# A state-space and mixture-of-experts block: loop written out, expert tables and one-hots on both row halves

## The chip, the cores and the metric

The kernel runs on one core of a Trainium2 chip. The metric is the device time of one execution in microseconds (us).

## The reference

One transformer block on x of shape (4, 1024, 128). First x + mixer(layernorm(x)), a state-space mixer in chunks of 64 positions; then x + ffn(layernorm(x)). The change touches the feed-forward part alone, two layers of a Kronecker mixture of experts:

```python
def kmoe(x_flat, W_router, A, B, scale, bias, ...):
    logits = x_flat @ W_router.T               # 64 experts
    vals, idx = jax.lax.top_k(logits, 2)
    probs = jax.nn.softmax(vals, axis=-1)
    Ag, Bg = A[idx], B[idx]                    # the chosen experts' tables
    Y = jnp.einsum('nkoi,nij,nkpj->nkop', Ag, xs, Bg)
    return jnp.einsum('nkop,nk->nop', Y, probs) * scale + bias
```

Eight positions make one token of 1024 values (32 x 32). The up layer has A and B of 64 x 32 for each of 64 experts, the down layer of 32 x 64; a gelu stands between them. All is in float32.

## The kernel before

The 4096 positions are worked in 8 segments of 512. A segment holds 64 tokens of the feed-forward part. The kernel is written by hand for each engine, with semaphores; the order of the work on an engine is the order of its calls. A pass i does the mixer of segment i and the feed-forward part of segment j = i - 1, the two interleaved. `passes` (L282) runs pass 0 (mixer alone), then a hardware loop over passes 1 to 7 (`eng.Fori`), then pass 8 (feed-forward alone). Each engine has its own loop, and no barrier stands at its back edge.

Choosing experts is done by matmuls. VectorE finds the two best experts of each token (`top2`, L589) and builds `hot`, 64 tokens x 2 x 64 experts, as one-hots; later the same times the probabilities (`weighted`, L605). TensorE turns each against the identity (`turned_hot`, L1162), two matmuls into 64 partitions of a bank, and VectorE copies that to `hot_u` or `hot_d` (L603, L617). `tab` holds the tables of the up layer on partitions 0 to 63 and of the down layer on 64 to 127, one expert on a partition; `hot_u` is zero in the lower rows and `hot_d` in the upper ones, so that a contraction over all 128 rows sees its own layer.

`choose` (L1170) then multiplies, for each of the 8 columns ("slots") of a group g, a slice of `tab` (the stationary operand) with `hot_u` or `hot_d` (64 columns) into one PSUM bank of 64 x 8 columns. The up layer uses four matmuls a column, each 32 output rows, at the four column positions of the array (rows of A with the weighted one-hots, rows of B with the plain ones); the down layer uses two of 64 output rows. Each layer has 8 groups, and four banks take turns (`SEL_BANKS`); group g from the fifth on waits until ScalarE has emptied the bank. ScalarE's `chosen` (L495, L499) copies each group to `wx`, one eviction of 128 x 512. A float32 matmul stands in the profile as two matmul records with a weight load each: 256 for half an up choice (4 groups), 256 for a whole down choice.

The order on TensorE in a pass (`one_pass`, L1286): `up_choose` of groups 0 to 3; transposes of the normed segment and the input projections; `up_choose` of groups 4 to 7; `up` products mixed with the mixer's work; `down_router`; `down_choose`; `down_first`, `down_second`, the mixer's scores and updates; six matmuls of ones that only keep the engine busy (L1115); the mixer's outputs and projection; the second norm; the router of the next feed-forward part and its two `turned_hot`. On ScalarE (L528) `chosen` of groups 0 to 3 stands ahead of `turned_rows` (the copy to `xnT`, L432), and groups 4 to 7 stand behind the gates (L445). In `down_choose` (L1245) the weighted one-hots are turned ahead of the third group and waited for ahead of the fourth.

Of the kernel before, what the change touches and what calls it, by code (L numbers as in the profile page):

```python
# [37 lines left out]
P = 128  # L38
# [44 lines left out]
def block_kernel(nc, x, first_weights, th_w2, w_out, w_up, bias_up, bias_down, expert_tables, w_down,  # L83
                 out, x1_scratch, x2_scratch):
    ctx = ExitStack()
    with ctx:
        def sb(name, shape, dt=FP32):
            return ctx.enter_context(nc.sbuf_tensor(name, shape, dt))
# [20 lines left out]
        wup = sb("wup", [P, RPT, E])  # L109


        tab = sb("tab", [P, F1, E])
        wdn = sb("wdn", [P, F2, E])
        bias_u = sb("bias_u", [P, F2])
        bias_d = sb("bias_d", [P, D2])
# [166 lines left out]
        def passes(eng, one_pass):  # L282


            one_pass(0, True, False)
            with eng.Fori(1, NSEG) as i:
                one_pass(i, True, True)
            one_pass(NSEG, False, True)

        @block.sync  # L290
        def _(sp):
            sp.dma_start(xin[:], x[0:SEG, :].rearrange("(c p) d -> p c d", p=P)).then_inc(s["x_in"], 16)
            sp.dma_start(early[:], first_weights).then_inc(s["early"], 16)
            for dst, src in ((w2[:], th_w2), (wout[:], w_out), (wup[:], w_up), *((bias_u[t * F1:(t + 1) * F1], bias_up) for t in range(2)),
                             *((bias_d[t * D1:(t + 1) * D1], bias_down) for t in range(4))):
                sp.dma_start(dst, src).then_inc(s["weights"], 16)
            sp.dma_start(tab[:], expert_tables).then_inc(s["tables"], 16)
            for t in range(2):
                sp.dma_start(wdn[t * F1:(t + 1) * F1], w_down).then_inc(s["tables"], 16)
            def ssm(i):  # L300
# [278 lines left out]
        def _(dve):  # L579
# [6 lines left out]
            dve.wait_ge(s["consts"], 8)  # L586
            dve.wait_ge(s["selfs"], 12)

            def top2(step, i, layer, logits, hot_rows, hot_ps):  # L589

                hot_made, hot_turned, hot_in, diff = (s[n] for n in (
                    ("up_hot", "up_hot_ps", "up_hot_in", "diff"),
                    ("dn_hot", "dn_hot_ps", "dn_hot_in", "ddiff"))[layer])
                apart(dve)
                step(V.max(top[:], logits))
                apart(dve)
                step(V.max_index(topi[:], top[:], logits))
                step(V.tensor_copy(topf[:], topi[:, 0:2]))
                V.tensor_tensor(hot[:], experts[:].unsqueeze(1).to_broadcast([TOK, 2, E]),
                                topf[:].unsqueeze(2).to_broadcast([TOK, 2, E]), ALU.is_equal).then_inc(hot_made, 1)  # L600
                V.tensor_tensor(pr[:, 0:1], top[:, 1:2], top[:, 0:1], ALU.subtract).then_inc(diff, 1)
                dve.wait_ge(hot_turned, i * 2 + 1)
                V.tensor_copy((hot_u, hot_d)[layer][hot_rows, 0].rearrange("p k n -> p (k n)"), hot_ps).then_inc(hot_in, 1)  # L603

            def weighted(step, i, layer, hot_rows, hot_ps):  # L605
                pexp, probs, scale, hot_turned, hot_in = (
                    (s["pexp"], s["probs"], scale_u, s["up_hot_ps"], s["up_hot_in"]),
                    (s["dpexp"], s["dprobs"], scale_d, s["dn_hot_ps"], s["dn_hot_in"]))[layer]
                dve.wait_ge(pexp, i + 1)
                step(V.tensor_scalar(pr[:, 2:3], pr[:, 1:2], 1.0, None, ALU.add))  # L610
                step(V.reciprocal(pr[:, 4:5], pr[:, 2:3]))
                step(V.tensor_tensor(pr[:, 5:6], pr[:, 4:5], pr[:, 1:2], ALU.mult))
                step(V.tensor_scalar(pr[:, 4:6], pr[:, 4:6], scale[0:TOK, 0:1], None, ALU.mult))
                V.tensor_tensor(hot[:], hot[:], pr[:, 4:6].unsqueeze(2).to_broadcast([TOK, 2, E]), ALU.mult)\
                    .then_inc(probs, 1)
                dve.wait_ge(hot_turned, i * 2 + 2)
                V.tensor_copy((hot_u, hot_d)[layer][hot_rows, 1].rearrange("p k n -> p (k n)"), hot_ps).then_inc(hot_in, 1)  # L617

            def reduce_angle(step, ang_, k_):

# [25 lines left out]
            def first_norm(step, i, first):  # L646

                dve.wait_ge(s["x_in"], i * 16 + 16)
                V.tensor_scalar(xpre[:, :, 0:TAPS - 1], xpre[:, :, SEG:], flags[:, bass.ds(i, 1)], None, ALU.mult)\
                    .then_inc(s["tails"], 1)  # L650
                layernorm_stats(step, xin, "var1", i)
                dve.wait_ge(s["rstd1"], i + 1)
                if not first:

                    dve.wait_ge(s["scr"], i * 32)
                for c in range(TILES):
                    V.tensor_scalar(xn[:, c], xin[:, c], mv[:, c, 0:1], rstd[:, c:c + 1], ALU.subtract, ALU.mult)\
                        .then_inc(s["xn1"], 1)
                if first:

                    for whole in (sel[:], xs[:, 0], hot_u[E:], hot_d[0:E], fdec[:]):
                        V.memset(whole, 0.0).then_inc(s["zeros"], 1)
                    V.tensor_tensor_scan(experts[:], ones[0:TOK, 0:E], ones[0:TOK, 0:E], -1.0, ALU.mult, ALU.add)\
                        .then_inc(s["zeros"], 1)
                    dve.wait_ge(s["zeros"], 9)
                    dve.wait_ge(s["weights"], 16 * 9)
                    for q in range(2):
                        V.tensor_scalar(wout[:, q], wout[:, q], nw[:, q:q + 1], None, ALU.mult).then_inc(s["scaled"], 1)
# [269 lines left out]

            def up_router(step, i):
                dve.wait_ge(s["lg_ps"], i + 1)  # L940
                top2(step, i, 0, bank[3][0:TOK, 0:E], slice(0, E), bank[1][0:E, 128:128 + 2 * TOK])
                weighted(step, i, 0, slice(0, E), bank[1][0:E, 256:256 + 2 * TOK])
                step.done()

            def down_router(j):
                step = Steps(dve, s["fv"], j, 7)
                dve.wait_ge(s["lgd_ps"], j + 1)
                top2(step, j, 1, bank[4][0:TOK, 0:E], slice(E, 2 * E), bank[5][E:2 * E, 0:2 * TOK])
                weighted(step, j, 1, slice(E, 2 * E), bank[5][E:2 * E, 128:128 + 2 * TOK])
                step.done()  # L950

            def results(j):
# [52 lines left out]
        def _(pe):  # L1005
# [156 lines left out]
            def turned_hot(ready, made, turned_ps, ps):  # L1162

                pe.wait_ge(s[made], ready)
                apart(pe)
                for k in range(2):
                    ins = mm(ps[:, k * TOK:(k + 1) * TOK], hot[:, k], ident[0:TOK, 0:TOK])
                ins.then_inc(s[turned_ps], 1)

            def choose(j, layer, g, ops):  # L1170

                ps = bank[SEL_BANKS[layer][g % 4]]
                if g >= 4:
                    pe.wait_ge(s["w_in"], j * 2 * NSEL + layer * NSEL + g - 3)
                    apart(pe)
                for at_, op in enumerate(ops):
                    cols = slice(at_ * TOK, (at_ + 1) * TOK)
                    for n in range(2):
                        tokens_ = slice(n * HALF, (n + 1) * HALF)
                        if layer == 0:  # L1180
                            mm(ps[n * F1:n * F1 + D1, cols], tab[:, op, 0:D1], hot_u[:, 1, :, tokens_])
                            ins = mm(ps[n * F1 + D1:(n + 1) * F1, cols], tab[:, op, D1:], hot_u[:, 0, n])
                        else:
                            ins = mm(ps[n * F1:(n + 1) * F1, cols], tab[:, op],
                                     hot_d[:, 1, :, tokens_] if op < D1 else hot_d[:, 0, n])
                ins.then_inc(s["sel_ps"], 1)

            def up_choose(j, groups):
                if groups[0] == 0:
                    pe.wait_ge(s["tables"], 16 * 3)  # L1190
                    pe.wait_ge(s["out_sb"], j)
                    pe.wait_ge(s["up_hot_in"], j * 2 + 2)
                    apart(pe)
                for g in groups:
                    choose(j, 0, g, range(g * SLOTS, (g + 1) * SLOTS))

            def up_first(j, g):
                if g == 0:
# [44 lines left out]
                ins.then_inc(s["lgd_ps"], 1)  # L1243

            def down_choose(j):  # L1245
                turned_hot(j + 1, "dn_hot", "dn_hot_ps", bank[5][E:2 * E])
                pe.wait_ge(s["dn_hot_in"], j * 2 + 1)
                apart(pe)
                for n, g in enumerate(DOWN_ORDER):
                    if n == 2:  # L1250
                        turned_hot(j + 1, "dprobs", "dn_hot_ps", bank[5][E:2 * E, 2 * TOK:])
                    if n == 3:
                        pe.wait_ge(s["dn_hot_in"], j * 2 + 2)
                        apart(pe)
                    choose(j, 1, n, range(g * SLOTS, (g + 1) * SLOTS))

            def down_first(j, g):
                if g == 0:
# [27 lines left out]
            def one_pass(i, ssm_part, ffn_part):  # L1286
# [42 lines left out]
                if ssm_part:  # L1329
                    kept_busy(6)  # L1330
                    outputs(i, 0)
                    outputs(i, 1)
                    projected(i)
                    second_norm(i)
                    up_router(i)
                    turned_hot(i + 1, "up_hot", "up_hot_ps", bank[1][0:E, 128:128 + 2 * TOK])
                    turned_hot(i + 1, "probs", "up_hot_ps", bank[1][0:E, 256:256 + 2 * TOK])

            passes(pe, one_pass)

# [67 lines left out]
```

## Time and profile before

| | |
|---|---|
| median of 3 runs | 1144.48 us (1129.45 to 1149.17) |
| the profiled execution | 1138.64 us |
| its span | 1136.4 us |
| TensorE matmuls (PE) | 810.1 us busy, 71%, x18256 |
| TensorE weight loads (PEld) | 641.7 us busy, 56%, x18256 |
| VectorE (DVE) | 556.8 us busy, 49%, x1371 |
| ScalarE (ACT) | 364.1 us busy, 32%, x512 |
| mean granted TensorE clock | 0.753 of full |

The span is the time between the first and the last instruction that the profiler recorded; the execution's own time is 2.2 us longer. PE is the matmuls and PEld the weight loads, which overlap. PEclk is the granted clock of TensorE as a share of 2.4 GHz; it has two levels, 1.2 and 2.4 GHz. "issue" as the reason of an idle time means that the profile shows nothing that the engine waited for. An engine name with q (PEq, PEldq, DVEq) is that engine's sequencer, SPq a DMA queue's issue. Most of TensorE's rows carry line 1008, the helper `mm`, and line 1016, the helper `transposes`, so the tiles' names tell the stage: `hot_u,tab` is the up choice, `hot_d,tab` the down choice, `ident,hot` the turned one-hots, `ident,xn` the transposes of the normed segment, `wx,xh` and `wx,hs` the up and down products, `wx,t` the second products.

### The profile page before, as it was taken

What the parts mean: (1) busy time and instruction counts of PE and PEld (TensorE: products, weight loads), DVE (VectorE), ACT (ScalarE), POOL (GpSimd) and SP (SyncE); (2) the same over time, 40 slices, a digit from 0 to 9 for tenths busy, and PEclk for the clock granted to TensorE, in tenths of its full rate; (3) what the DMA queues carried; (4) which work ended last, traced back from release to release, by engine and by line L of the source; (5) the groups of instructions that cost most, each with busy time, mean ns of one, the idle gap of its engine ahead of it and who ended that gap; (6) DMA issues with size and microseconds to landing.
All of it is one profiled execution on the core that took longest, in us unless ns stands there. A gap on an engine that the chain in (4) does not pass through costs nothing.

```text
span 1136.4 us, 40897 instructions
## 1 busy us (share of the span) xinstructions
PE 810.1 (71%) x18256; PEld 641.7 (56%) x18256; DVE 556.8 (49%) x1371; ACT 364.1 (32%) x512; POOL 36.4 (3%) x56
## 2 busy tenths in 40 slices
PE   4156787757877588766788578884888758777576
PEld 2145557645666457564576455764567545666565
DVE  5862556536463286523665245552555535554101
ACT  3200654015530256003550054400653005530333
POOL 1000000010000000000000000000000010000000
PEclk9565879758896689757896587865869757988688
DMA  6101010021000210011100201002010020000200
GB/s 193 31 1 39 11 39 4 3 58 27 16 4 2 58 40 4 3 29 31 39 4 3 49 11 39 4 2 54 11 34 4 3 58 19 24 4 1 58 3 12
DMA packets 71121, 29.14 MB, mean 26 GB/s; under 512 B 53344, under 2 KB 66320, under 8 KB 70672
## 3 DMA queue, kind: packets, MB, share of 16 engines
q1 hardware_dynamic: 70928, 26.28, 10.2%
q8 instruction: 156, 2.56, 0.9%
q14 instruction: 37, 0.30, 0.1%
HBM read 11.59 MB, written 6.29 MB: 16 GB/s over the span
## 4 chain that ended last, share of the span: by engine, by line
PE 58%; DVE 14%; issue 14%; ACT 11%; POOL 2%; DVEq 0%; ACTq 0%; POOLq 0%
PE bank L1008 56%; ACT wx L499 3%; PE bank L1016 2%; ACT t L508 2%; DVE x L927 1%; DVE xn L936 1%; ACT t L516 1%; POOL rstd L409 1%; POOL rstd L413 1%; DVE cv L703 1%; DVE stats L628 1%; DVE arena L862 1%; DVE tmp L915 1%; DVE arena L774 1%; ACT L454 1%
## 5 line engine op out<-in xcount | busy, mean ns | idle before, releaser
L499 ACT ACTIVATE wx<-bank 128x512 f32<-128x512 f32 x128 | 125.9, 1088 | 97.2 <-PE bank L1008 97.0
L1008 PE MATMUL bank<-hot_u,tab 128*32 128x64 f32 x4096 | 80.0, 247 | 41.9 <-issue 40.7
L1008 PEld LDWEIGHTS bank<-hot_u,tab 128*32 128x32 f32 x4096 | 74.7, 129 | 51.5 <-issue 51.5
L1008 PE MATMUL bank<-arena 64*32 64x64 f32 (+2 forms) x1792 | 67.5, 309 | 41.8 <-issue 20.1
L1008 PEld LDWEIGHTS bank<-wx,t 128*32 128x32 f32 (+1 forms) x2048 | 58.9, 149 | 65.3 <-issue 64.9
L485 ACT ACTIVATE arena<-arena 128x512 f32<-128x512 f32 x16 | 10.1, 630 | 249.9 <-DVE arena L916 249.9
L1008 PEld LDWEIGHTS bank<-arena 64*32 64x32 f32 (+2 forms) x1792 | 58.2, 177 | 52.3 <-issue 51.1
L1008 PE MATMUL bank<-wx,t 128*32 128x32 f32 (+1 forms) x2048 | 66.9, 238 | 18.6 <-issue 11.2
L508 ACT ACTIVATE t<-bank,im_row 128x512 f32<-128x512 f32 x64 | 40.5, 683 | 100.4 <-PE bank L1008 100.4
L1008 PE MATMUL bank<-hot_d,tab 128*64 128x64 f32 x2048 | 65.7, 227 | 3.8 <-DVE hot_d L603 3.8
L1008 PEld LDWEIGHTS bank<-hot_d,tab 128*64 128x64 f32 x2048 | 63.6, 142 | 5.3 <-issue 4.7
L1008 PE MATMUL bank<-wx,xh 32*64 32x64 f32 x2048 | 48.2, 258 | 25.4 <-ACT t L508 14.7
L1008 PE MATMUL bank<-arena,ss 32*64 32x64 f32 x1024 | 65.6, 313 | 0.0
L1008 PE MATMUL bank<-wdn,hs 64*32 64x64 f32 x2048 | 60.8, 218 | 6.6 <-ACT hs L521 6.6
L1008 PEld LDWEIGHTS bank<-arena,ss 32*64 32x64 f32 x1024 | 62.7, 212 | 4.3 <-issue 4.3
L1008 PEld LDWEIGHTS bank<-wdn,hs 64*32 64x32 f32 x2048 | 60.0, 135 | 7.1 <-issue 7.1
L1008 PEld LDWEIGHTS bank<-wx,xh 32*64 32x64 f32 x2048 | 43.5, 168 | 31.2 <-issue 31.2
L1008 PE MATMUL bank<-xnT,early 128*128 128x512 f32 (+1 forms) x96 | 52.3, 688 | 9.0 <-ACT xnT L432 9.0
L1016 PE MATMUL bank<-ident,xn 128*128 128x128 f32 x64 | 14.6, 370 | 61.4 <-DVE xn L936 52.1
L1008 PE MATMUL bank<-bias_u,ident 128*128 128x512 f32 x64 | 52.5, 914 | 5.2 <-ACT hs L521 5.2
L1008 PE MATMUL bank<-keep,ones 128*128 128x512 f32 x96 | 55.5, 739 | 0.0
L1008 PE MATMUL bank<-wx,hs 64*64 64x32 f32 x2048 | 38.8, 225 | 23.3 <-issue 13.3
(191 smaller groups left out, 1180.0 us busy)
## 6 DMA issues: line engine op xcount, KB each, us to landing
arena<-cv SPq DMA_DIRECT2D x128, 64.0 KB, 2.0
xin<-in_L_attn_x SPq DMA_DIRECT2D x9, 256.0 KB, 2.9
tab<-in_expert_tables SPq DMA_DIRECT2D x1, 2048.0 KB, 9.3
wdn<-in_w_down SPq DMA_DIRECT2D x2, 1024.0 KB, 15.2
x_scratch<-x SPq DMA_DIRECT2D x8, 256.0 KB, 2.4
x_scratch<-xn SPq DMA_DIRECT2D x8, 256.0 KB, 2.3
xh<-x_scratch SPq DMA_DIRECT2D x16, 128.0 KB, 2.7
res<-x_scratch SPq DMA_DIRECT2D x32, 64.0 KB, 2.4
```

What stands on the lines that cost most here:

```text
L409: alone(G.tensor_tensor(rstd[:], mv[:, :, 0], minus_half[:], ALU.pow), s["rms"], i + 1)
L413: alone(G.tensor_tensor(rstd[:], mv[:, :, 1], minus_half[:], ALU.pow), s["rstd2"], i + 1)
L454: A.activation(dts[:, 4, :], dts[:, 3, :], ACT.Ln).then_inc(s["softln"], 1)
L499: A.activation(wx[:, :, g * SLOTS:(g + 1) * SLOTS].rearrange("p n o -> p o n"), bank[SEL_BANKS[layer][n % 4]][:].rearrange("p (o n) -> p o ...
L508: A.activation(t12[:, t], bank[4 + t][:], ACT.Identity, scale=im_row[:, 0:1]).then_inc(s["t1_in"], 1)
L516: A.activation(t12[:, t], bank[4 + t][:], ACT.Copy).then_inc(s["t2_in"], 1)
L628: ins = V.bn_stats(stats[:, c], src[:, c])
L703: ins = V.scalar_tensor_tensor(cv[:, ORDER[a]], xpre[:, ORDER[a], k:k + SEG], cw[:, ORDER[a], k:k + 1], cv[:, ORDER[a]], ALU.mult, ALU.add)
L774: V.tensor_tensor(xd[:, q].rearrange("p c (h n) -> p c h n", h=2), bank[(3, 0)[q]][:].rearrange("p (c h n) -> p c h n", c=TILES, h=2), dtx ...
L862: V.tensor_tensor(gs[:, h], bank[(3, 0, 1, 2)[h]][:].rearrange("p (c n) -> p c n", n=P), causal_ok[:, :].unsqueeze(1).to_broadcast([P, TIL ...
L1008: return T.matmul(o, l, r, start=start, stop=stop)
L1016: ins = T.transpose(dst[:, c * P:(c + 1) * P], src[:, c * P:(c + 1) * P], ident[:])
```

## The change

The loop over passes becomes a Python loop: all nine passes stand in the program, and i is a constant in each. `tab` gets a layer axis, and both layers' tables are loaded to partitions 0 to 63 and again to 64 to 127. `turned_hot` issues its two matmuls twice, once for each half of the partitions, and the copies write all of `hot_u` and `hot_d`; two memsets go. `choose` takes two groups at a time: for each column it works one group from rows 0 to 63 and the next group from rows 64 to 127, into two banks, column by column in turn. The waits for both banks stand ahead of the pair, and both groups' last columns stand at its end. In `down_choose` the wait for the weighted one-hots now stands ahead of the third group. ScalarE's part is as before.

```diff
-        tab = sb("tab", [P, F1, E])
+        tab = sb("tab", [P, 2, F1, E])
...
         def passes(eng, one_pass):
-            one_pass(0, True, False)
-            with eng.Fori(1, NSEG) as i:
-                one_pass(i, True, True)
-            one_pass(NSEG, False, True)
+            for i in range(NSEG + 1):
+                one_pass(i, i < NSEG, i > 0)
...
-            sp.dma_start(tab[:], expert_tables).then_inc(s["tables"], 16)
+            for layer in range(2):
+                for half in range(2):
+                    sp.dma_start(tab[half * E:(half + 1) * E, layer],
+                                 expert_tables[layer * E:(layer + 1) * E]).then_inc(s["tables"], 16)
...
-                V.tensor_copy((hot_u, hot_d)[layer][hot_rows, 0].rearrange("p k n -> p (k n)"), hot_ps).then_inc(hot_in, 1)
+                V.tensor_copy((hot_u, hot_d)[layer][:, 0].rearrange("p k n -> p (k n)"), hot_ps).then_inc(hot_in, 1)
...
-                    for whole in (sel[:], xs[:, 0], hot_u[E:], hot_d[0:E], fdec[:]):
+                    for whole in (sel[:], xs[:, 0], fdec[:]):
...
-                for k in range(2):
-                    ins = mm(ps[:, k * TOK:(k + 1) * TOK], hot[:, k], ident[0:TOK, 0:TOK])
+                for half in range(2):
+                    for k in range(2):
+                        ins = mm(ps[half * E:(half + 1) * E, k * TOK:(k + 1) * TOK], hot[:, k], ident[0:TOK, 0:TOK])
                 ins.then_inc(s[turned_ps], 1)
 
-            def choose(j, layer, g, ops):
-
-                ps = bank[SEL_BANKS[layer][g % 4]]
-                if g >= 4:
-                    pe.wait_ge(s["w_in"], j * 2 * NSEL + layer * NSEL + g - 3)
-                    apart(pe)
-                for at_, op in enumerate(ops):
+            def choose(j, layer, n, groups):
+
+                for half in range(2):
+                    if n + half >= 4:
+                        pe.wait_ge(s["w_in"], j * 2 * NSEL + layer * NSEL + n + half - 3)
+                        apart(pe)
+                for at_ in range(SLOTS):
                     cols = slice(at_ * TOK, (at_ + 1) * TOK)
-                    for n in range(2):
-                        tokens_ = slice(n * HALF, (n + 1) * HALF)
-                        if layer == 0:
-                            mm(ps[n * F1:n * F1 + D1, cols], tab[:, op, 0:D1], hot_u[:, 1, :, tokens_])
-                            ins = mm(ps[n * F1 + D1:(n + 1) * F1, cols], tab[:, op, D1:], hot_u[:, 0, n])
-                        else:
-                            ins = mm(ps[n * F1:(n + 1) * F1, cols], tab[:, op],
-                                     hot_d[:, 1, :, tokens_] if op < D1 else hot_d[:, 0, n])
-                ins.then_inc(s["sel_ps"], 1)
+                    for half in range(2):
+                        ps = bank[SEL_BANKS[layer][(n + half) % 4]]
+                        rows_ = slice(half * E, (half + 1) * E)
+                        op = groups[half] * SLOTS + at_
+                        for t in range(2):
+                            tokens_ = slice(t * HALF, (t + 1) * HALF)
+                            if layer == 0:
+                                mm(ps[t * F1:t * F1 + D1, cols], tab[rows_, 0, op, 0:D1], hot_u[rows_, 1, :, tokens_])
+                                ins = mm(ps[t * F1 + D1:(t + 1) * F1, cols], tab[rows_, 0, op, D1:],
+                                         hot_u[rows_, 0, t])
+                            else:
+                                ins = mm(ps[t * F1:(t + 1) * F1, cols], tab[rows_, 1, op],
+                                         hot_d[rows_, 1, :, tokens_] if op < D1 else hot_d[rows_, 0, t])
+                        if at_ == SLOTS - 1:
+                            ins.then_inc(s["sel_ps"], 1)
...
-                for n, g in enumerate(DOWN_ORDER):
+                for n in range(0, NSEL, 2):
                     if n == 2:
-                        turned_hot(j + 1, "dprobs", "dn_hot_ps", bank[5][E:2 * E, 2 * TOK:])
-                    if n == 3:
+                        turned_hot(j + 1, "dprobs", "dn_hot_ps", bank[5][:, 2 * TOK:])
                         pe.wait_ge(s["dn_hot_in"], j * 2 + 2)
                         apart(pe)
-                    choose(j, 1, n, range(g * SLOTS, (g + 1) * SLOTS))
+                    choose(j, 1, n, DOWN_ORDER[n:n + 2])
```

## Rows read from the trace of the kernel before

**Rows 1.** Page: GB/s in 40 slices; instruction queue; chain by engine.
```profile
GB/s 193 31 1 39 11 39 4 3 58 27 16 4 2 58 40 4 3 29 31 39 4 3 49 11 39 4 2 54 11 34 4 3 58 19 24 4 1 58 3 12
...
q8 instruction: 156, 2.56, 0.9%
...
PE 58%; DVE 14%; issue 14%; ACT 11%; POOL 2%; DVEq 0%; ACTq 0%; POOLq 0%
```

**Rows 2.** Timeline, TensorE, last pass: start, us, what, idle before it.
```profile
1072.20 1.99 PE L1008 MATMUL bank<-hot_u,tab 128*32 128x64 f32 x127 [1.55 <-issue]
1075.76 0.87 PE L1008 MATMUL bank<-hot_u,tab 128*32 128x64 f32 x45 [1.57 <-issue]
```

**Rows 3.** Branch of TensorE at L286: duration in ns min/median/max.
```profile
L286 PEldq COMPARE_BRANCH  x7: 76/3742/4190, 246.7 to 1062.3; - x7
```

**Rows 4.** Timeline, TensorE, start of pass 1, 115.5 to 137 us.
```profile
116.09 0.66 PE L1008 MATMUL bank<-ident,hot 64*64 64x64 f32 x4 [1.48 <-DVE hot L614]
117.21 6.06 PE L1008 MATMUL bank<-hot_u,tab 128*32 128x64 f32 x256 [0.47 <-DVE hot_u L617]
123.21 0.66 PE L1016 MATMUL bank<-ident,xn 128*128 128x128 f32 x4
...
131.22 3.25 PE L1008 MATMUL bank<-hot_u,tab 128*32 128x64 f32 x210
135.96 0.87 PE L1008 MATMUL bank<-hot_u,tab 128*32 128x64 f32 x46 [1.49 <-issue]
```

**Rows 5.** Timeline, TensorE, start of pass 2, 246 to 258.6 us.
```profile
246.56 0.66 PE L1008 MATMUL bank<-ident,hot 64*64 64x64 f32 x4 [1.48 <-DVE hot L614]
250.55 5.68 PE L1008 MATMUL bank<-hot_u,tab 128*32 128x64 f32 x240 [3.33 <-issue]
...
257.97 0.66 PE L1016 MATMUL bank<-ident,xn 128*128 128x128 f32 x4
```

**Rows 6.** Timeline, TensorE, start of pass 7, 925.7 to 942.5 us.
```profile
929.15 0.66 PE L1008 MATMUL bank<-ident,hot 64*64 64x64 f32 x4 [1.48 <-DVE hot L614]
...
940.13 0.66 PE L1016 MATMUL bank<-ident,xn 128*128 128x128 f32 x4
```

**Rows 7.** Timeline, ScalarE, 112 to 142 us.
```profile
122.21 2.16 ACT L499 ACTIVATE wx<-bank 128x512 f32<-128x512 f32 x2 [0.23 <-PE bank L1008]
124.18 0.62 ACT L432 ACTIVATE xnT<-bank 128x512 f32<-128x512 f32 x1
...
134.13 3.81 ACT L499 ACTIVATE wx<-bank 128x512 f32<-128x512 f32 x4
```

**Rows 8.** Timeline, all engines, down choice of pass 1.
```profile
178.35 2.02 ACT L499 ACTIVATE wx<-bank 128x512 f32<-128x512 f32 x2 [1.92 <-PE bank L1008]
...
179.18 0.44 PE L1008 MATMUL bank<-ident,hot 64*64 64x64 f32 x4
...
179.55 5.82 PE L1008 MATMUL bank<-hot_d,tab 128*64 128x64 f32 x192
...
180.75 5.74 ACT L499 ACTIVATE wx<-bank 128x512 f32<-128x512 f32 x6 [0.38 <-PE bank L1008]
...
186.63 2.27 PE L1008 MATMUL bank<-wx,hs 64*64 64x32 f32 x128 [1.26 <-ACT wx L499]
```

**Rows 9.** Windows: busy us (x instructions) by engine, then PEclk, DMA share, GB/s.
```profile
177.10:185.40 8.30, 8.21 (x260) 7.96 (x260) 6.38 (x14) 6.66 (x7) 0.00 (x0) 1.00 0.02 5
186.60:200.60 14.00, 10.51 (x516) 8.88 (x516) 6.03 (x13) 2.17 (x4) 0.00 (x0) 1.00 0.02 5
728.70:745.30 16.60, 13.40 (x514) 11.72 (x514) 5.59 (x13) 2.17 (x4) 0.00 (x0) 0.72 0.02 4
817.80:846.60 28.80, 25.95 (x407) 17.09 (x407) 14.62 (x27) 13.56 (x20) 1.04 (x1) 0.59 0.15 38
956.70:981.10 24.40, 20.30 (x407) 13.39 (x407) 13.67 (x26) 13.26 (x19) 1.04 (x1) 0.79 0.18 45
```

**Rows 10.** Groups of instructions by form: busy us, mean ns, idle before.
```profile
L1008 PE MATMUL bank<-ident,hot 64*64 64x64 f32 x128 | 17.8, 278 | 31.4 <-DVE hot L599 19.6 <-DVE hot L614 11.8
```

More of the change, by code:

```diff
@@ L587, in _, with top2 @@
             dve.wait_ge(s["selfs"], 12)
-            def top2(step, i, layer, logits, hot_rows, hot_ps):
+            def top2(step, i, layer, logits, hot_ps):
                 hot_made, hot_turned, hot_in, diff = (s[n] for n in (
@@ L602, in top2, with weighted @@
                 dve.wait_ge(hot_turned, i * 2 + 1)
-                V.tensor_copy((hot_u, hot_d)[layer][hot_rows, 0].rearrange("p k n -> p (k n)"), hot_ps).then_inc(hot_in, 1)
-            def weighted(step, i, layer, hot_rows, hot_ps):
+                V.tensor_copy((hot_u, hot_d)[layer][:, 0].rearrange("p k n -> p (k n)"), hot_ps).then_inc(hot_in, 1)
+            def weighted(step, i, layer, hot_ps):
                 pexp, probs, scale, hot_turned, hot_in = (
@@ L616, in weighted @@
                 dve.wait_ge(hot_turned, i * 2 + 2)
-                V.tensor_copy((hot_u, hot_d)[layer][hot_rows, 1].rearrange("p k n -> p (k n)"), hot_ps).then_inc(hot_in, 1)
+                V.tensor_copy((hot_u, hot_d)[layer][:, 1].rearrange("p k n -> p (k n)"), hot_ps).then_inc(hot_in, 1)
             def reduce_angle(step, ang_, k_):
@@ L664, in first_norm @@
                         .then_inc(s["zeros"], 1)
-                    dve.wait_ge(s["zeros"], 9)
+                    dve.wait_ge(s["zeros"], 7)
                     dve.wait_ge(s["weights"], 16 * 9)
@@ L940, in up_router @@
                 dve.wait_ge(s["lg_ps"], i + 1)
-                top2(step, i, 0, bank[3][0:TOK, 0:E], slice(0, E), bank[1][0:E, 128:128 + 2 * TOK])
-                weighted(step, i, 0, slice(0, E), bank[1][0:E, 256:256 + 2 * TOK])
+                top2(step, i, 0, bank[3][0:TOK, 0:E], bank[1][:, 128:128 + 2 * TOK])
+                weighted(step, i, 0, bank[1][:, 256:256 + 2 * TOK])
                 step.done()
@@ L947, in down_router @@
                 dve.wait_ge(s["lgd_ps"], j + 1)
-                top2(step, j, 1, bank[4][0:TOK, 0:E], slice(E, 2 * E), bank[5][E:2 * E, 0:2 * TOK])
-                weighted(step, j, 1, slice(E, 2 * E), bank[5][E:2 * E, 128:128 + 2 * TOK])
+                top2(step, j, 1, bank[4][0:TOK, 0:E], bank[5][:, 0:2 * TOK])
+                weighted(step, j, 1, bank[5][:, 128:128 + 2 * TOK])
                 step.done()
@@ L1188, in up_choose @@
             def up_choose(j, groups):
                 if groups[0] == 0:
-                    pe.wait_ge(s["tables"], 16 * 3)
+                    pe.wait_ge(s["tables"], 16 * 6)
                     pe.wait_ge(s["out_sb"], j)
@@ L1193, in up_choose @@
                     apart(pe)
-                for g in groups:
-                    choose(j, 0, g, range(g * SLOTS, (g + 1) * SLOTS))
+                for g in groups[::2]:
+                    choose(j, 0, g, (g, g + 1))
             def up_first(j, g):
@@ L1245, in down_choose @@
             def down_choose(j):
-                turned_hot(j + 1, "dn_hot", "dn_hot_ps", bank[5][E:2 * E])
+                turned_hot(j + 1, "dn_hot", "dn_hot_ps", bank[5])
                 pe.wait_ge(s["dn_hot_in"], j * 2 + 1)
                 apart(pe)
-                for n, g in enumerate(DOWN_ORDER):
+                for n in range(0, NSEL, 2):
                     if n == 2:
-                        turned_hot(j + 1, "dprobs", "dn_hot_ps", bank[5][E:2 * E, 2 * TOK:])
-                    if n == 3:
+                        turned_hot(j + 1, "dprobs", "dn_hot_ps", bank[5][:, 2 * TOK:])
                         pe.wait_ge(s["dn_hot_in"], j * 2 + 2)
                         apart(pe)
-                    choose(j, 1, n, range(g * SLOTS, (g + 1) * SLOTS))
+                    choose(j, 1, n, DOWN_ORDER[n:n + 2])
             def down_first(j, g):
@@ L1335, in one_pass @@
                     up_router(i)
-                    turned_hot(i + 1, "up_hot", "up_hot_ps", bank[1][0:E, 128:128 + 2 * TOK])
-                    turned_hot(i + 1, "probs", "up_hot_ps", bank[1][0:E, 256:256 + 2 * TOK])
+                    turned_hot(i + 1, "up_hot", "up_hot_ps", bank[1][:, 128:128 + 2 * TOK])
+                    turned_hot(i + 1, "probs", "up_hot_ps", bank[1][:, 256:256 + 2 * TOK])
             passes(pe, one_pass)
```

## The prediction

> **What bounds the kernel now.** The page comes first: the chain that ended last is TensorE for 58% and "issue" for 14% [rows 1], so the question is what TensorE waits for in "issue". The page also shows an instruction queue of 156 packets and 2.56 MB [rows 1], that is 16 KB a packet. TensorE issues 18256 matmuls and as many weight loads. The timeline of the last pass shows how the two go together: in one unbroken stream of expert matmuls, a group of 127 begins at 1072.20 us, runs 1.99 us, and then nothing runs for 1.57 us with "issue" as the reason; the next group begins at 1075.76, and the one before had ended 1.55 us ahead of 1072.20 [rows 2]. 127 or 128 matmuls with their weight loads are 256 instructions; if that is one packet, of 64 bytes an instruction (my inference), TensorE's 36,512 instructions are 143 of the 156 packets. So in dense stretches TensorE gets 256 instructions every 3.56 us, 27.7 ns a matmul, whatever the array could do, which there was 15.7 ns (1.99/127). One block ahead seems to be in store: after a quiet stretch the first boundary costs nothing and the second does.
>
> Next the back edge. TensorE's branch at L286 takes 3742 ns in the median; the least of the seven, 76 ns, is the one that falls through [rows 3]. Passes 1 and 8 are entered without a taken branch, 2 to 7 with one. From the end of the turned one-hots to the transposes that follow the first half of the up choice, pass 1 takes 123.21 - 116.75 = 6.46 us [rows 4], pass 2 257.97 - 247.22 = 10.75 us [rows 5], pass 7 940.13 - 929.81 = 10.32 us [rows 6]. The loss is 4.3 and 3.9 us, of which 2.9 is the longer idle time ahead of the first matmul (3.33 against 0.47) and the rest stalls inside the choice, since the fetch starts from nothing.
>
> Third, ScalarE. It empties each chosen group, 0.96 to 1.08 us each, and these are on the chain: xnT is copied at 124.18, after two evictions that began at 122.21, and the four of the second half run unbroken from 134.13 to 137.94 [rows 7], when the up products can start. In the down choice the first eviction begins at 178.35, the last six end at 186.49, and the products begin at 186.63 [rows 8]: 8.1 us for eight evictions, so ScalarE paces that stretch, not the matmuls.
>
> **The loop written out.** It removes six taken back edges on each engine. TensorE's are on the chain: (4.3 + 3.9)/2 = 4.1 us each, 24.5 us in all. No other engine stands behind them to keep the time: VectorE meets its own stall at the same moment, and once both are gone TensorE begins the up choice at once, as in pass 1, where the transposes followed the choice without a wait [rows 4]. The lower end is the idle time alone, 6 x 2.9 = 17 us; the upper end is 29, if later stalls of the pass shrink as well. The register instructions of the loop I cost at nothing: an engine's sequencer works them off while its last instruction runs, and in the chain the sequencers (DVEq, ACTq, POOLq) have 0% [rows 1]; if each 0% were nearly a half, it would be a gain of some 5 us more. Block boundaries now fall elsewhere in each pass; on average I take the stalls as before. SyncE's DMAs and GpSimd's four small steps are issued earlier or at the same place and are not late in any pass.
>
> The Trainium skill, Runtime: NRT & Kernel Launch, section Instruction fetch mechanics, says that a taken branch out of the fetched pages stalls, and also that straight-line fetch is hidden because the sequencer dispatches more slowly than blocks arrive. The trace agrees with the first half by 3.7 us a branch; it disagrees with the second by 1.57 us of idle in every 3.56. By the page's second half the row halves would pay as the first rival has it.
>
> **The choice in 64-row tiles, two groups at a time.** The instruction count does not change: still 256 matmuls for the half of an up choice and 256 for a down choice. What could change is the array's rate. Up, first half: it now takes 6.06 us [rows 4]. After, the 512 instructions cross two block boundaries, 3.56 us apart, and the other 256 instructions run at between 1.0 and 2.0 us (twice the array rate seen, or the same), so it ends 4.6 to 5.6 us after its start; I take 5.4, a gain of 0.7. But both groups of a pair now end together, so ScalarE has two evictions after the last matmul where it had one: +1.04. Net +0.4 us before xnT. Second half: it starts at 131.22, ended at 135.96 + 0.87 = 136.83, and ends about 136.6 after; ScalarE then has two evictions to go, to 138.8 instead of 137.94, +0.8. Together +1.2 a pass, +9.6 us over eight. The ends: -0.8 a pass (both stretches at 4.6 us) and +2 (no gain in either, two evictions in both).
>
> Down: the matmuls now run 30.3 ns apart (5.82 us for 192, seen as 8.2 us busy in 8.3 at full clock [rows 9]). Twice as fast, they would still wait for ScalarE's eight evictions, which start 0.2 us earlier; against that stand a wait for the weighted one-hots that moved ahead of the third group, with groups 3 to 8 behind it on TensorE, and a block boundary in the wrong place. I take 0, ends -0.5 and +1.
>
> **One-hots on both halves.** Each turning issues eight matmul records where it issued four: two calls a pass on the up side (0.66 us for four, at half clock [rows 4]), two on the down side (0.44 us [rows 8]). The mean record lasts 278 ns [rows 10]; the new tile's records start after the old one's and overlap with their last, so three more starts each: (0.66 - 0.28)/3 x 3 = 0.38 us twice, and (0.44 - 0.23) = 0.21 once; the second on the down side lies beside ScalarE's evictions. 0.97 us a pass, 7.8 us over eight; ends 0 and 2 x 0.66 + 0.44 = 1.8 a pass, 14 us. The copies go over 128 partitions instead of 64 with the same columns, no dearer. Two memsets in pass 0 go: 0.3 us each, beside projections. The table load grows by 2 MB, 10.9 us at the 193 GB/s of the page's first slice of 28.4 us; the second slice moves 31 GB/s and has room for it [rows 1], and the first choice needs it at 117.21 [rows 4]. That idle second slice is the cover; without it, 10.9 us once.
>
> **The sum.** -24.5 + 9.6 + 0 + 7.8 = -7.1 us. The profiled execution took 1138.64 us (span 1136.4), so 1131.5 on its footing; the median of the three runs is 1144.48, 5.8 above it, and the runs spread over 20 us. I forecast the middle of 1131.5 and 1144.5 - 7.1 = 1137.4: 1134 us. A change under 2%, 23 us, is about what a measurement of this kernel can't tell from none.
>
> **Rivals.** (A) The array is what bounds the choice, and twice as many tiles halve it. Up, first half: 3.0 us, the first pair after 1.5; ScalarE then runs four evictions from 118.8 to 123.1 instead of to 124.4, -1.25. Second half 0, as ScalarE is busy with the gates until 134.13. Down -0.3. -1.55 x 8 = -12.4, so -24.5 - 12.4 + 7.8 = -29: 1109 to 1115, say 1111. For it: in pass 1 the first half at partly half clock showed no "issue" gap [rows 4]. Against it: the bursts and gaps of [rows 2]. The Trainium skill, TensorEngine Tiling (Array Packing), section Theoretical Speedup, gives up to 2x for a contraction of 64 or less, and that would be this rival; its section PSUM Bottleneck warns that the copy out then binds, which is what the ScalarE rows show here.
>
> (B) TensorE loses its full clock. The choices become short bursts with gaps, and the stretches behind them run at 1.2 GHz where they ran at 2.4. Prices from rows: the stretch from the down products to the updates took 14.00 us at a granted clock of 1.00 and 16.60 us at 0.72; the up products to the down router 24.40 us at 0.79 and 28.80 at 0.59 [rows 9]. If the first price falls on seven passes (18) and the second on three in full and four by half (22), that is 40 us, 1131.5 + 40 = 1172, slower. It is slower than before once the loss passes 7 us in all, and by over 2% once it passes 36, 4.5 a pass. For it: in pass 1 the clock is 1.00 in the down choice while TensorE is busy 8.2 of 8.3 us, and that would fall. Against it: the idle of each back edge goes too.
>
> (C) Writing the loop out gives nothing, because the blocks of the straight code arrive as late as the loop's. Then 1138.6 + 17.4 = 1156, within 2%. Passes 1 and 8 speak against it.
>
> **The numbers.** Forecast 0.50, A 0.23, B 0.17, C 0.10. Faster by over 2% (under 1121.6) is A and a small part of the forecast, where the back edges give 29 and the pairs cost nothing: 0.30. Slower by over 2% (over 1167.4) is most of B: 0.14. The rest, 0.56, is no change that can be told. The range reaches into A, to 1106, and to the smaller losses of B, to 1168; the forecast's own range is 1118 to 1152.
>
> **What would show it.** Right: no branch at L286; about 6.5 us from the turned one-hots to the transposes in every pass; 3.5 us between bursts in the choices; evictions of a pair running back to back after the last matmul of the up choice; first products of the down side no earlier after the start of the down choice. Wrong: "issue" gaps gone in the choices and the up halves near 3 us (A); stretches behind the choices at a granted clock near 0.5 (B); a new idle time of 3 us at the start of each pass (C).

## The result, and the profile after

The changed kernel takes 1158.14 us (median of 4 runs, 1155.67 to 1158.88) where the kernel before took 1137.20 (4 runs beside it): a ratio of 1.0196, 95% interval 1.0146 to 1.0247. The forecast was a small gain, 1134 us. The time lies on the other side of no change, outside the forecast's own range (1118 to 1152) and inside the wide one (1106 to 1168) that took in the rivals. The profiled execution took 1155.67 us, its span 1154.0, at a mean granted clock of 0.711 (before 0.753).

The chain by engine of the changed kernel, against [rows 1]:

```profile
PE 58%; DVE 14%; issue 13%; ACT 12%; POOL 2%; DVEq 0%; ACTq 0%; POOLq 0%
```

The chain has the same shape. The branch of [rows 3] is gone. Timeline of TensorE at the start of pass 1, against [rows 4], and at the start of pass 2, against [rows 5]:

```profile
116.48 0.70 PE L1009 MATMUL bank<-ident,hot 64*64 64x64 f32 x8 [1.48 <-DVE hot L615]
117.77 1.75 PE L1009 MATMUL bank<-hot_u,tab 64*32 64x64 f32 x105 [0.59 <-DVE hot_u L618]
121.48 2.07 PE L1009 MATMUL bank<-hot_u,tab 64*32 64x64 f32 x128 [1.96 <-issue]
125.20 0.65 PE L1009 MATMUL bank<-hot_u,tab 64*32 64x64 f32 x23 [1.66 <-issue]
...
131.75 6.49 PE L1009 MATMUL bank<-xnT,early 128*128 128x512 f32 x10
```

```profile
255.53 3.11 PE L1009 MATMUL bank<-hot_u,tab 64*32 64x64 f32 x205 [0.59 <-DVE hot_u L618]
260.43 0.74 PE L1009 MATMUL bank<-hot_u,tab 64*32 64x64 f32 x51 [1.79 <-issue]
...
267.12 7.07 PE L1009 MATMUL bank<-xnT,early 128*128 128x512 f32 x10
```

Three things are to be seen. The back edge's idle time is gone: 0.59 us ahead of the choice instead of 3.33. The choice is now bursts and stalls for instructions: 128 matmuls in 2.07 us, 16.2 ns each at 1.2 GHz, then 1.66 us of nothing; a block begins every 3.72 us (121.48 to 125.20). And the ten long projection matmuls take 6.5 and 7.1 us. The windows of pass 2, up choice (first half), projections, and down choice to the first product, first for the kernel before and then for the changed one, say why; the number after ACT's and POOL's is the granted clock:

```profile
250.50:258.00 7.50, 5.96 (x257) 5.49 (x257) 2.67 (x14) 3.12 (x3) 1.01 (x1) 0.72 0.06 12
259.60:266.00 6.40, 6.38 (x22) 2.89 (x22) 2.95 (x6) 3.39 (x6) 0.00 (x0) 1.00 0.00 0
310.30:319.80 9.50, 8.24 (x264) 7.99 (x265) 7.51 (x16) 7.76 (x8) 0.00 (x0) 1.00 0.02 4
```

```profile
255.50:261.20 5.70, 3.88 (x257) 3.58 (x258) 2.34 (x13) 1.99 (x3) 1.01 (x1) 0.73 0.22 36
263.50:274.10 10.60, 10.59 (x20) 4.70 (x20) 3.85 (x10) 3.30 (x6) 0.00 (x0) 0.59 0.00 0
321.10:331.00 9.90, 5.51 (x268) 4.81 (x268) 8.70 (x17) 7.61 (x8) 0.00 (x0) 0.96 0.02 5
```

The projections, the same instructions in both, take 10.6 us at 0.59 instead of 6.4 at 1.00. ScalarE's rows against [rows 7]:

```profile
125.76 1.90 ACT L500 ACTIVATE wx<-bank 128x512 f32<-128x512 f32 x2 [1.79 <-PE bank L1009]
127.47 0.62 ACT L433 ACTIVATE xnT<-bank 128x512 f32<-128x512 f32 x1
```

Both evictions of the second pair begin only as its last matmuls end (125.76 against 125.20 + 0.65 = 125.85), as was expected.

### The profile page after: what moved, and what is told of

Same layout as the page of the kernel before. It is cut to its first block, busy times and chain, and to the rows that moved or that the text cites. A ratio compares the mean times of both kernels' runs of the same rounds, so it can differ in the third digit from the quotient of the medians.

```text
span 1154.0 us, 39669 instructions
## 1 busy us (share of the span) xinstructions
PE 799.9 (69%) x18384; PEld 613.7 (53%) x18384; DVE 554.6 (48%) x1369; ACT 359.5 (31%) x512; POOL 36.4 (3%) x56
## 4 chain that ended last, share of the span: by engine, by line
PE 58%; DVE 14%; issue 13%; ACT 12%; POOL 2%; DVEq 0%; ACTq 0%; POOLq 0%
PE bank L1009 56%; ACT wx L500 5%; PE bank L1017 2%; ACT t L509 2%; DVE arena L863 1%; ACT L522 1%; DVE x L928 1%; DVE xn L937 1%; ACT hs L522 1%; POOL rstd L410 1%; POOL rstd L414 1%; DVE stats L629 1%; DVE cv L704 1%; DVE tmp L916 1%; DVE arena L917 0%
## 5 line engine op out<-in xcount | busy, mean ns | idle before, releaser
L500 ACT ACTIVATE wx<-bank 128x512 f32<-128x512 f32 x128 | 121.7, 1078 | 86.0 <-PE bank L1009 85.7
L1009 PE MATMUL bank<-hot_u,tab 64*32 64x64 f32 x4096 | 59.4, 269 | 37.2 <-issue 32.5
L1009 PE MATMUL bank<-xnT,early 128*128 128x512 f32 (+1 forms) x96 | 71.3, 901 | 12.3 <-ACT xnT L433 12.3
L1009 PEld LDWEIGHTS bank<-hot_u,tab 64*32 64x32 f32 x4096 | 52.2, 125 | 48.2 <-issue 47.5
L1009 PE MATMUL bank<-wx,hs 64*64 64x32 f32 x2048 | 45.0, 247 | 23.4 <-ACT wx L500 17.5
L1009 PE MATMUL bank<-hot_d,tab 64*64 64x64 f32 x2048 | 44.4, 239 | 17.4 <-ACT wx L500 6.1
L1009 PEld LDWEIGHTS bank<-wx,hs 64*64 64x64 f32 x2048 | 42.5, 167 | 25.5 <-issue 25.1
L704 DVE SCALAR_TENSOR_TENSOR cv<-xpre,early,cv 128x512 f32<-128x512 f32 x72 | 54.1, 752 | 2.5
L1009 PE MATMUL bank<-bias_u,ident 128*128 128x512 f32 x64 | 49.6, 868 | 5.6 <-ACT hs L522 5.6
```

Of the source, the lines that this page charges most:

```text
L500: A.activation(wx[:, :, g * SLOTS:(g + 1) * SLOTS].rearrange("p n o -> p o n"), bank[SEL_BANKS[layer][n % 4]][:].rearrange("p (o n) -> p o ...
L704: ins = V.scalar_tensor_tensor(cv[:, ORDER[a]], xpre[:, ORDER[a], k:k + SEG], cw[:, ORDER[a], k:k + 1], cv[:, ORDER[a]], ALU.mult, ALU.add)
L1009: return T.matmul(o, l, r, start=start, stop=stop)
```

## The experiments

All were timed in 4 runs, beside 4 to 7 runs of the kernel before. The table gives, as means over passes 1 to 7 of one profiled execution, the time of each stage in us and in brackets the granted clock in it: *gap* from the last router matmul to the first of the up choice; *up 1* the first half of the up choice; *wait* until the projections begin; *proj.* until the second half of the choice; *down* from the first matmul of the down choice to the first down product. The stages are cut at the first and last matmul records of the tiles' names.

| kernel | median us | ratio, 95% interval | gap | up 1 | wait | proj. | down |
|---|---|---|---|---|---|---|---|
| before | 1137.20 | 1 | 7.5 | 6.8 (0.70) | 1.6 | 7.1 (0.90) | 9.7 (0.97) |
| changed | 1158.14 | 1.0196, 1.0146 to 1.0247 | 4.9 | 6.2 (0.57) | 2.3 | 10.6 (0.59) | 9.7 (0.91) |
| e1_written_out | 1115.04 | 0.9802, 0.9743 to 0.9861 | 4.9 | 5.8 (0.71) | 1.6 | 6.9 (0.93) | 9.5 (1.00) |
| e2_halves_in_loop | 1184.84 | 1.0419, 1.0346 to 1.0492 | 7.7 | 7.3 (0.50) | 2.3 | 10.2 (0.61) | 9.3 (0.89) |
| e3_filler | 1120.65 | 0.9850, 0.9784 to 0.9916 | 4.7 | 5.5 (0.72) | 2.4 | 6.5 (0.98) | 9.3 (0.99) |
| e4_in_turn | 1186.97 | 1.0425, 1.0352 to 1.0498 | 4.9 | 6.9 (0.50) | 1.7 | 10.4 (0.60) | 12.8 (0.55) |
| e5_twice_as_many | 1335.37 | 1.1757, 1.1704 to 1.1811 | 4.9 | 12.7 (0.63) | 1.7 | 10.3 (0.61) | 18.7 (0.89) |
| e6_written_filler | 1110.56 | none computed | 4.4 | 5.9 (0.92) | 1.6 | 6.4 (1.00) | 9.9 (0.95) |
| e7_rows64_only | 1192.58 | 1.0509, 1.0459 to 1.0559 | 4.9 | 7.1 (0.50) | 1.7 | 10.3 (0.61) | 12.7 (0.64) |
| e8_up_rows64 | 1164.71 | 1.0258, 1.0215 to 1.0302 | 4.9 | 7.2 (0.50) | 1.7 | 10.3 (0.60) | 9.7 (0.97) |

**The two parts apart.** e1 is the kernel before with only this edit; e2 is the changed kernel with it undone.

```diff
-            one_pass(0, True, False)
-            with eng.Fori(1, NSEG) as i:
-                one_pass(i, True, True)
-            one_pass(NSEG, False, True)
+            for i in range(NSEG + 1):
+                one_pass(i, i < NSEG, i > 0)
```

> The kernel before with nothing changed but the loop written out. Theory (back edges on the chain cost 4.1 us each, and the choice in pairs on 64 rows is what loses time by way of the TensorE clock): 24 us faster than before, about 1115 us, projections in some 6.7 us a pass as in pass 1 of the kernel before. Rival (straight code is no better, its blocks arrive as late): 1137 us, no change. A second rival (writing out alone already takes the clock away, since the engine gets its blocks in another rhythm): 1150 us or more with projections near 11 us.

> The changed kernel with the hardware loop put back, so the 64-row tiles in pairs alone. Theory (pairs lose the clock and add an eviction to the wait of the up products): 5 to 6 us a pass over the kernel before, 1180 us. Rival (the two parts of the change only do harm together, as the start of the choice without a back edge is what runs at half clock): 1140 to 1150 us.

e1 took 20.7 us less than the kernel before (1135.69 beside it), with the projections at full clock in five of seven passes (6.4 us; 8.1 in passes 1 and 3, at 0.79); e2 took 49.2 us more. The rivals of both fall: straight code is faster by itself, and the paired row halves do their harm with a back edge as without one. The sum, +28.5, is near the +20.9 of the whole change; the rest is within what the intervals allow.

**Is it the clock?** e3 puts matmuls of ones where TensorE only waits, in the changed kernel:

```diff
+                if i > 0:
+                    filler(3, 1, 512)
                 pe.wait_ge(s["xnT"], i + 1)
...
+                    filler(7, 4, 512)
                     second_norm(i)
                     up_router(i)
+                    filler(7, 1, 384)
                     turned_hot(i + 1, "up_hot", "up_hot_ps", bank[1][:, 128:128 + 2 * TOK])
+                    filler(7, 1, 384)
                     turned_hot(i + 1, "probs", "up_hot_ps", bank[1][:, 256:256 + 2 * TOK])
```

> The changed kernel with matmuls of ones added where TensorE only waits: four of 512 columns ahead of the second norm's transposes, one of 384 ahead of each turned one-hot of the up side, one of 512 ahead of the input projections. Nothing else differs. Theory (the clock is lost because the choices no longer fill the engine): the projections run at full clock again, 6.7 instead of 11 us, and the kernel takes about 30 us less than the changed one, 1125 to 1130. Rival (the second eviction of each pair and the stalls for instructions are the loss): projections faster by some but the total at 1155 or above, since the added matmuls also cost blocks of instructions.

Measured: 1120.65 us, 37.5 less than the changed kernel, by adding work. Windows of pass 4, up choice and projections:

```profile
512.20:517.30 5.10, 3.73 (x257) 3.43 (x257) 2.36 (x13) 1.95 (x2) 1.01 (x1) 0.67 0.36 58
519.70:526.10 6.40, 6.38 (x22) 2.89 (x22) 2.89 (x6) 3.33 (x6) 0.00 (x0) 1.00 0.00 0
```

The choice still has its stalls (busy 3.73 of 5.10), the wait is still 2.4 us, and yet the projections are back at 6.4. So of the 43 us between e1 and the changed kernel the clock is most. The same filler on e1 (e6, below) moved the median by 4.5, so not all of the 37.5 is a loss made good. Note that e3 keeps the 64-row tiles in their pairs: what it fills is the time in which TensorE waited.

**What takes the clock.** The rival in the prediction named the bursts and gaps. e4 keeps the 64-row tiles but works a pair's groups one after the other, four tiles at a time at the old rhythm:

```diff
-                for at_ in range(SLOTS):
-                    cols = slice(at_ * TOK, (at_ + 1) * TOK)
-                    for half in range(2):
+                for half in range(2):
+                    for at_ in range(SLOTS):
+                        cols = slice(at_ * TOK, (at_ + 1) * TOK)
```

> The changed kernel with the two groups of a pair one after the other, each still on its own row half, instead of column by column in turn. Theory (eight tiles at once empty the stream of instructions early, and TensorE's idle share then loses the clock; and two evictions stand behind each pair): four tiles at a time run at the rate of before, the clock comes back, 1115 to 1125 us. Rival (a contraction over 64 rows instead of 128 is what lets the clock fall, in whatever order): 1145 to 1155 us, only the second eviction saved.

It was slower than the changed kernel, 1186.97 us. The theory, that four tiles in the old rhythm bring the clock back, fell; the rival of this run held in kind, but it had put the time at 1145 to 1155. e7 then makes the one edit that is left, on e1 (for each of the three matmuls of `choose`, and e8 for the two of the up layer alone):

```diff
-                            mm(ps[n * F1:n * F1 + D1, cols], tab[:, op, 0:D1], hot_u[:, 1, :, tokens_])
+                            mm(ps[n * F1:n * F1 + D1, cols], tab[0:E, op, 0:D1], hot_u[0:E, 1, :, tokens_])
...
-                            ins = mm(ps[n * F1:(n + 1) * F1, cols], tab[:, op],
-                                     hot_d[:, 1, :, tokens_] if op < D1 else hot_d[:, 0, n])
+                            ins = mm(ps[n * F1:(n + 1) * F1, cols], tab[E:, op],
+                                     hot_d[E:, 1, :, tokens_] if op < D1 else hot_d[E:, 0, n])
```

> The kernel with the loop written out alone, and one edit: the matmuls of both choices read 64 rows of the tables and one-hots instead of 128, 64 of which are zero. Order, groups, waits, copies as before; no group is paired. Theory (fewer rows of the array at work let the granted clock fall): the first half of the up choice at a granted clock of 0.50, the projections 10 to 11 us instead of 6.9, the down choice at 0.55 and 12 to 13 us, 1175 to 1190 us. Rival (what cost the clock in the changed kernel is the order and the doubled one-hots): 1110 to 1120 us.

> The same with 64 rows in the up choice alone, the down choice over 128 rows as before. Theory: the up side's share, the 3.5 us of the projections and 1 to 2 us around them in each pass, 1115 + 40 = 1155 us, and the down choice at full clock and 9.5 us. Rival (the loss of the down choice is the larger or follows from the up side): down choice slower than 10 us too.

The rows left out of the matmuls met zeros in the one-hots, so the values are the same and so are the instructions, their number and their order. It cost 77.5 us over e1, 49.7 of them by the up choice alone (the estimate was 40; e7's range was missed by 3 us). Windows of pass 2, up choice (first half), projections, down choice, of e1 and then of e7:

```profile
245.80:251.80 6.00, 5.63 (x257) 5.38 (x258) 2.28 (x13) 3.07 (x3) 1.01 (x1) 0.72 0.21 35
253.30:259.70 6.40, 6.36 (x20) 2.88 (x20) 2.87 (x6) 3.31 (x6) 0.00 (x0) 1.00 0.00 0
304.20:313.70 9.50, 8.21 (x260) 7.99 (x261) 7.51 (x16) 7.77 (x8) 0.00 (x0) 1.00 0.01 3
```

```profile
260.60:267.70 7.10, 7.06 (x257) 6.92 (x258) 2.35 (x13) 3.24 (x3) 1.01 (x1) 0.50 0.19 32
269.40:279.50 10.10, 10.08 (x24) 4.58 (x25) 3.84 (x10) 3.35 (x6) 0.00 (x0) 0.62 0.00 0
327.80:342.60 14.80, 13.61 (x260) 13.44 (x260) 10.99 (x24) 8.57 (x8) 0.00 (x0) 0.51 0.01 3
```

In e7 TensorE is busy 7.06 of 7.10 us, with no gap at all, and the clock stays at 0.50 from the first matmul to the last; in e1 it is busy 5.63 of 6.00 and the clock rises on the way. So gaps are not needed to miss the full clock; the same stream over 64 rows instead of 128 is enough. The down choice runs mostly at 1.2 GHz in five of e7's seven passes (13.6 to 14.8 us) and at 2.4 GHz in two, passes 4 and 6, at 9.3 and 8.9 us; what decides between them stays open.

Is that how the changed kernel loses it? Its pairs work both row halves in turn, and its trace shows something else. Pass 2, the first burst of the up choice, the stretch up to the projections, and the projections:

```profile
255.53:258.60 3.07, 3.07 (x205) 2.87 (x205) 1.70 (x11) 1.07 (x2) 1.01 (x1) 0.51 0.40 66
258.60:262.00 3.40, 1.36 (x57) 1.00 (x55) 0.61 (x3) 1.72 (x3) 0.00 (x0) 1.00 0.00 0
262.00:272.20 10.20, 8.69 (x16) 4.13 (x17) 2.54 (x6) 3.24 (x6) 0.00 (x0) 0.50 0.01 2
```

After 205 matmuls without a gap the clock rises, over 64-row tiles; then the stall for instructions and the wait for xnT leave TensorE busy 1.36 of 3.40 us, and the projections run at 0.50. It goes like this in passes 2, 6 and 7, whose first bursts are the longest (205, 219 and 190 matmuls); in passes 1, 3, 4 and 5 the first stall comes after 105 to 176, and the clock stays at 0.50 through the choice. e5 below does the same over 128 rows. In e4 and e7, one row half at a time, the clock does not rise in the first half of any pass, though the stream of e7 has no gap. So e7 shows a second way to lose the clock, and for the changed kernel the traces and e3 speak for the bursts and gaps; no run has the pairs without the gaps, so how much the rows add there is not shown.

**What the pairs are worth.** e4 against the changed kernel differs only in the pairing: 28.8 us in favour of the pairs. Down 12.8 against 9.7 us, up 6.9 against 6.2, less 0.6 for the second eviction in the wait. Much of the first is the clock again, 0.55 against 0.91. With the array at 1.2 GHz its rate binds again, and there eight tiles help: 16.2 to 16.7 ns a matmul in the bursts of the changed kernel, 27.5 (7.05 us for 256) in e7. The Trainium skill, TensorEngine Tiling (Array Packing), Theoretical Speedup, gives up to 2x for this; the bursts show 1.65x to 1.70x.

**Are the choices bound by instructions?** e5 is e1 with each matmul of the choices cut in two of 32 columns:

```diff
-                            mm(ps[n * F1:n * F1 + D1, cols], tab[:, op, 0:D1], hot_u[:, 1, :, tokens_])
-                            ins = mm(ps[n * F1 + D1:(n + 1) * F1, cols], tab[:, op, D1:], hot_u[:, 0, n])
+                                mm(ps[n * F1:n * F1 + D1, cols], tab[:, op, 0:D1], hot_u[:, 1, k, tokens_])
+                                ins = mm(ps[n * F1 + D1:(n + 1) * F1, cols], tab[:, op, D1:], hot_u[:, 0, n, part])
```

(`cols` is the half's 32 columns, `part` its 32 tokens, k counts the two halves; the down layer likewise.)

> The kernel with the loop written out alone, and each matmul of both choices cut into two of 32 columns: the same columns in all, twice the instructions. Theory (256 instructions come every 3.56 us, so dense stretches are bound by them): the first half of the up choice has 1024 instructions and takes at least 3 x 3.56 + 1.7 = 12.4 us instead of 5.8, the second half the same, the down choice 12 to 15 us instead of 9.5; some 17 us a pass over eight passes, 1115 + 135 = 1250 us. Rival (the array's columns bound the choice): stretches and total within 2% of 1115.

The first half of the up choice went from 5.8 to 12.7 us (12.4 expected), and the timeline of TensorE in pass 2 shows the same pattern as [rows 2]:

```profile
277.74 1.31 PE L1006 MATMUL bank<-hot_u,tab 128*32 128x32 f32 x128 [1.62 <-issue]
281.74 1.49 PE L1006 MATMUL bank<-hot_u,tab 128*32 128x32 f32 x94 [2.69 <-issue]
```

128 matmuls take 1.31 us and the next block comes 4.00 us after the last. The rival, columns, falls. The down choice took 18.7 us, not 12 to 15, and there without stalls for instructions: in pass 2 at full clock 384 matmuls of 32 columns ran unbroken in 11.39 us, 29.7 ns each, where 192 of 64 columns had run at 30.3 [rows 8]. The number of matmuls sets that time too, by a cost of each one and not by the blocks. The total came 85 us above the estimate, in part because this kernel lost the clock too: projections at 0.61, without any change of rows. In pass 2 the clock is at 1.00 from 276.2 to 279.6 us, with TensorE busy 1.31 us of it, and at 0.50 from there on through most of the projections. Whether the longer stalls or the shorter matmuls did it here was not separated.

**A version that beats both.** e1 does, by 2% against the kernel before. e6 is e1 with e3's filler:

> The kernel with the loop written out alone, plus matmuls of ones where TensorE only waits: four of 512 columns ahead of the second norm's transposes, one of 384 ahead of each turned one-hot of the up side, one of 512 ahead of the input projections. Theory (the clock is worth most where it is lowest): the end of the pass at 0.53 of the clock rises to 0.7 or more and gives 1 us, the first half of the up choice is bound by instructions and gives nothing, so 1105 to 1115 us. Rival (fillers cost blocks of instructions and delay): 1115 to 1125.

Its four runs took 1098.12, 1104.88, 1116.25 and 1121.34 us, median 1110.56, and e1's span 1110.27 to 1117.43. Two lie below all of e1's and two do not, so the kernels are not told apart; by the two lower ones alone the filler would be worth 13.5 us. In the profiled execution (1104.88) the projections run at 1.00 in every pass.

## Why the prediction was wrong

- **Back edges, 24.5 us: right in place, somewhat smaller.** e1 gained 20.7 us, its ratio's interval being 16 to 29. The gap fell from some 8.0 to 4.9 us in passes 2 to 7, and no new stall took its place.
- **Instructions bound the choices: right for the up choice,** by e5. In the changed kernel TensorE is idle for a third of the first half (0.33 in the mean of passes 1 to 7; e1 0.04).
- **First half of the up choice, 5.4 us: too low.** 6.2 in the mean. Passes 1 and 5, with two stalls (in pass 1 of 1.96 and 1.66 us, the rows above), took 8.1 and 8.0 us; the others, with one, 4.9 to 5.9.
- **The second eviction: right in kind, wrong in one place.** The wait before the projections grew by 0.7 us, where +1.04 was priced; but the second half, priced at +0.8 a pass, moved by 0.1. ScalarE, itself late from the slower projections, still runs its four evictions unbroken there.
- **Doubled one-hots, 7.8 us: mis-sized.** Eight records took 0.70 us where four took 0.66; in the gap the two calls together add less than 0.1 us a pass. The matmuls of the two column halves overlap from the start, not one after another as I had costed.
- **Down choice, 0: right in the mean** (9.7 against 9.5 in e1), as ScalarE paces it. Single passes took 8.8 to 11.1 us, so the mean hides gains and losses.
- **The step that failed is the one that cost rival B.** The forecast took the clock as unchanged, and B had a chance of 0.17. It happened: from e1 to the changed kernel the projections go from 6.9 to 10.6 us, 3.7 of the 6.5 us that a pass grew by (45.4 us of span, nearly all in seven passes). B priced the stretches behind the products and left out the projections, where most of the loss fell; the stretch from the up products to the down router grew by 1.5 us, the one behind the down products not at all. That its 40 us is near the 43 between e1 and the changed kernel is luck. Its evidence pointed to the down choice, where the clock held at 0.91, and not to the up choice. Its reason, bursts with gaps, fits what the changed kernel's trace shows in passes 2, 6 and 7; e7 shows that the clock can be missed without any gap.

So the prediction's sum held in sign for its named terms, and what turned the result was a term that it had set to zero.

## What to carry to other kernels

An array that works on zeros is not idle work to be cut without a look at the clock: before narrowing a contraction, price the stretch behind it at 1.2 GHz, above all if it holds long matmuls. The same goes for a change that turns an even stream into bursts and waits. Where TensorE runs short matmuls back to back, count instructions first: at 256 in 3.6 to 4.0 us a faster array has nothing to do. And a change made of two parts is worth two kernels: here one gained 2% and the other lost 4%, and the sum hid both.

## What was not expected of the hardware

- The same stream of matmuls ran at a granted clock of 0.50 over 64 rows, one half at a time, busy 7.06 of 7.10 us, and at 0.72, rising to 1.00, over 128 rows, half of which meet zeros, busy 5.63 of 6.00 (e7, e1). In pairs over both row halves the clock rose in three passes of seven. A high busy share in the profile is no sign of the full clock. Why the rows count stays open; a kernel with nonzero values in all 128 rows was not run.
- Added matmuls made a kernel faster by 37.5 us (e3).
- Turning the one-hots twice cost 0.04 us a call and not 0.38.
